# Values of two heads as one step of the last attention layer

**Trace summary.** The page is one execution under the profiler, slowest core; times in us unless marked ns, Lnnn a source line. Parts: engine busy times, 40 slices in busy tenths (PEclk is TensorE's granted clock), DMA queues, the critical chain, the costliest instruction groups (busy, mean ns, idle before and its releaser), DMA issues.

```text
span 2037.8 us, 28441 instructions
## 1 busy us (share of the span) xinstructions
PE 1515.4 (74%) x9958; PEld 1211.0 (59%) x9958; DVE 1008.0 (49%) x3000; ACT 859.4 (42%) x2466; POOL 400.1 (20%) x388
## 2 busy tenths in 40 slices
PE   5493968779777686887969678788686868878570
PEld 5392746657566474766757557575564747656560
DVE  4533665731546556523455766325466565144224
ACT  1131555643515455454325655525163564552220
POOL 2303051310010414100020432100205041000115
PEclk7696979889988898989969898899788988899795
DMA  8363000000000000000000000000000000000671
GB/s 351 120 235 142 1 1 1 1 1 1 0 3 9 1 1 1 1 1 0 1 11 1 1 1 1 1 1 1 11 1 1 1 1 1 1 1 1 203 218 56
DMA packets 36077, 70.50 MB, mean 35 GB/s; under 512 B 4960, under 2 KB 25056, under 8 KB 34912
## 3 DMA queue, kind: packets, MB, share of 16 engines
q1 hardware_dynamic: 23936, 58.32, 8.1%
q0 software_dynamic: 3072, 6.30, 0.9%
q10 hardware_dynamic: 8928, 4.07, 0.7%
HBM read 49.40 MB, written 19.27 MB: 34 GB/s over the span
## 4 chain that ended last, share of the span: by engine, by line
PE 55%; DVE 22%; ACT 9%; issue 6%; POOL 5%; DMA 2%; SPq 2%; ACTq 0%; DVEq 0%; POOLq 0%
PE P L593 50%; DVE scr L489 3%; PE P L845 2%; POOL scr L2239 1%; ACT opr L1291 1%; ACT scr L1392 1%; DVE tiny L1776 1%; DVE scr L1841 1%; PE P L827 1%; POOL rstd L2248 1%; DVE scr L1826 1%; DVE stats L1715 1%; DVE xall L1727 1%; PE P L700 1%; DVE tiny L1807 1%
## 5 line engine op out<-in xcount | busy, mean ns | idle before, releaser
L593 PE MATMUL P<-scr 128*128 128x64 f32 (+4 forms) x2112 | 262.9, 340 | 11.8 <-ACT scr L1392 8.2
L593 PE MATMUL P<-opr 128*128 128x256 f32 (+1 forms) x896 | 202.2, 323 | 54.1 <-ACT opr L1298 26.7
L593 PE MATMUL P<-scr,resident 128*128 128x256 f32 (+2 forms) x1200 | 236.8, 354 | 3.8 <-ACT scr L1234 3.8
L2248 POOL TENSOR_TENSOR rstd<-ve,const 128x2 f32<-128x2 f32 x64 | 45.6, 714 | 966.5 <-DVE ve L1721 956.4
L593 PEld LDWEIGHTS P<-scr,resident 128*128 128x128 f32 (+1 forms) x1200 | 203.2, 200 | 28.7 <-ACT scr L1234 4.4
L593 PEld LDWEIGHTS P<-scr 128*128 128x128 f32 (+2 forms) x2112 | 182.3, 152 | 62.0 <-issue 11.9
L593 PEld LDWEIGHTS P<-opr 128*128 128x128 f32 x896 | 153.9, 212 | 99.4 <-issue 77.4
L1858 DVE CUSTOM_DVE_ANT_0 scr<-P,const,tiny 128x128 f32<-128x128 f32 (+1 forms) x256 | 94.2, 414 | 96.1 <-PE P L593 95.6
L1354 ACT ACTIVATE scr<-scr,tiny 128x128 f32<-128x128 f32 (+1 forms) x256 | 113.8, 445 | 62.8 <-DVE tiny L1858 62.3
L593 PE MATMUL P<-resident,shT 128*128 128x512 f32 x192 | 109.5, 722 | 32.5 <-DVE scr L1826 19.4
L593 PE MATMUL P<-opr,constr 128*128 128x256 f32 x512 | 109.9, 311 | 29.8 <-DVE scr L1767 29.2
(11 more groups left out here) (233 smaller groups left out, 2802.4 us busy)
## 6 DMA issues: line engine op xcount, KB each, us to landing
resident<-in_l SPq DMA_DIRECT2D x39, 384.0 KB, 4.3
resident<-in_l SPq DMA_DIRECT2D x23, 578.0 KB, 6.6
rows<-resident SPq DMA_DIRECT2D x4, 2688.0 KB, 28.8
scr<-rows ACTq DMA_DIRECT2D x62, 64.0 KB, 4.2
rows<-scr SPq DMA_DIRECT2D x62, 64.0 KB, 4.1
resident<-in_l SPq DMA_DIRECT2D x1, 3114.0 KB, 10.9
resident<-in_l SPq DMA_DIRECT2D x1, 2816.0 KB, 18.1
small<-in_small SPq DMA_DIRECT2D x1, 2588.0 KB, 14.2
```

What stands on the lines that cost most here:

```text
L593: return pe.matmul(out_, lhsT, rhs, start=start, stop=stop)
L2248: g.tensor_tensor(rstd[s][:, :], ve[s][:, :], C("mhalf", 0, 2), ALU.pow).then_inc(rstd_ready[s], 1)
```

**Old kernel.**

| what | before |
|---|---|
| time, median of 3 runs (lowest to highest) | 2033.57 us (2032.06 to 2035.42) |
| time of the profiled execution | 2039.78 us |
| its span in the profile | 2037.8 us |
| PE busy | 1515.4 us, 74% |
| DVE busy | 1008.0 us, 49% |
| ACT busy | 859.4 us, 42% |
| share of PE in the chain that ended last | 55% |

**Computes.**

```python
q = jnp.einsum('btd,hdo->btho', query, W_Q)
k = jnp.einsum('btd,hdo->btho', query, W_K)
V = jnp.einsum('btd,hde->bthe', query, W_V)
q = jnp.tanh(q) * (PI / 4)
k = jnp.tanh(k) * (PI / 4)
cos_k, sin_k = (jnp.cos(k), jnp.sin(k))
cos_q, sin_q = (jnp.cos(q), jnp.sin(q))
cos_KV = jnp.cumsum(cos_k * V, axis=1)
sin_KV = jnp.cumsum(sin_k * V, axis=1)
heads = cos_q * cos_KV + sin_q * sin_KV
cos_K = jnp.cumsum(cos_k, axis=1)
sin_K = jnp.cumsum(sin_k, axis=1)
denom = cos_q * cos_K + sin_q * sin_K + EPS
heads = heads / denom
return jnp.einsum('deh,bthe->btd', W_O, heads)
```

**Patch.**

`l6_values` now makes both heads of a pair in one step, at odd h only, one step later than the first head of the pair had it. Its four products go first head, second head, first head, second head, where before each head's two products followed each other and the scores of the next head came between the heads. One signal a pair replaces one a head. In another layer (the second attention), the wait for the copied stacks moves from ahead of the first scores into the function that makes them.

```diff
@@ signals
-        ... l6_o ... = ... signal("l6_o", 16) ...
+        ... l6_o ... = ... signal("l6_o", 8) ...
@@ def l2_scores(s, i, j), PE
                     if j == 0:
+                        if i == 0:
+                            pe.wait_ge(st_in[s], st_in.at(c, 3))
                         pe.wait_ge(l2_qm[s], l2_qm.at(c, i))
@@ PE
-                def l6_values(s, h):
-                    p = h // 2
-                    pe.wait_ge(l6_atd[s], l6_atd.at(c, h))
-                    if p > 1 and h % 2 == 0:
+                def l6_values(s, p):
+
+                    pe.wait_ge(l6_atd[s], l6_atd.at(c, 2 * p + 1))
+                    if p > 1:
                         pe.wait_ge(l6_ot[s], l6_ot.at(c, p - 2))
-                    o, a = P[s][2 + p % 2][64 * (h % 2):64 * (h % 2) + 64, :], l6_at[s][:, h % 4, :]
-                    mm(o[:, 0:256], l6_v[s][:, 0, 64 * h:64 * h + 64], a[:, 0:256], True, False)
-                    mm(o[:, 128:256], l6_v[s][:, 1, 64 * h:64 * h + 64], a[:, 256:384], False, True).then_inc(l6_o[s], 1)
+                    for t in range(2):
+                        for h in (2 * p, 2 * p + 1):
+                            o, a = P[s][2 + p % 2][64 * (h % 2):64 * (h % 2) + 64, :], l6_at[s][:, h % 4, :]
+                            ins = mm(o[:, 128 * t:256], l6_v[s][:, t, 64 * h:64 * h + 64], a[:, 256 * t:256 + 128 * t], t == 0, t == 1)
+                    ins.then_inc(l6_o[s], 1)
@@ PE, order of the second attention
-                yield 25
-                pe.wait_ge(st_in[s], st_in.at(c, 3))
                 for j in range(4):
                     yield 25 + 1.7 * j
                     l2_scores(s, 0, j)
@@ PE, order of the last attention
                 for h in range(H3 + 2):
                     yield 367 + 2.2 * h
-                    if h > 1:
-                        l6_values(s, h - 2)
+                    if h > 1 and h % 2:
+                        l6_values(s, (h - 3) // 2)
                     if h < H3:
                         l6_scores(s, h)
@@ def l6_keep_o(s, p), ACT
-                    act.wait_ge(l6_o[s], l6_o.at(c, 2 * p + 1))
+                    act.wait_ge(l6_o[s], l6_o.at(c, p))
@@ def l6_causal(s, h), DVE
                     if h > 3:
-                        dve.wait_ge(l6_o[s], l6_o.at(c, h - 4))
+                        dve.wait_ge(l6_o[s], l6_o.at(c, (h - 4) // 2))
```

More of the change, by code:

```diff
@@ L464, in build @@
         l6_vp, l6_va = signal("l6_vp", 4), signal("l6_va", 4)
-        l6_qm, l6_a, l6_atd, l6_o, l6_ot = signal("l6_qm", 16), signal("l6_a", 16), signal("l6_atd", 16), signal("l6_o", 16), signal("l6_ot", 8)
+        l6_qm, l6_a, l6_atd, l6_o, l6_ot = signal("l6_qm", 16), signal("l6_a", 16), signal("l6_atd", 16), signal("l6_o", 8), signal("l6_ot", 8)
         l7_lg, l7_lgb, l7_pr = (signal(n) for n in ("l7_lg", "l7_lgb", "l7_pr"))
```

**Effect.** Run time went down by 2.4%.

| what | before | after |
|---|---|---|
| median (lowest to highest), same chip | 2034.49 us (2032.06 to 2038.42) | 1986.05 us (1984.34 to 1988.96) |
| ratio to before, 95% interval | | 0.9763 (0.9752 to 0.9775) |
| span of the profiled execution | 2037.8 us | 1983.4 us |
| first mask to first residual sum, in each turn | 41.8 us | 28.2 us |
| period of a pair of heads, both streams | 4.67 us | 2.82 us |

The account below looks back on a forecast made before the run. PE was taken as the bound in each turn's stretch of this attention layer. Overlapping values save 50 us, less 1.5 us lost in each of four turns, leaving 44 us: 1990 us predicted, range 1981 to 2006 us.

Parts of the forecast that it names:

- 58 ns a record over four column blocks: Another stage: 32 records of 256 elements take 1.86 us, against some 200 ns each here; so blocks overlap nearly fully.
- two halves would run side by side: In this layer's values: a pair of heads then costs about 0.79 us instead of 1.58 us.
- the scores at an unchanged 0.38 us: In steady state on PE: one head of one stream costs 0.38 us for its scores; no saving counted there.
- 64 times 0.79 us is 50 us: Values' saving over the four stretches: 8 pairs, 2 streams, 4 turns, at 0.79 us each.
- 1.5 us lost in each turn: Stretch ends: 1 us from last values already overlapping, 0.5 us from first steps and the uncovered last mask.
- The rival, that the first head's records block the second's and the time stays at about 2037 us,: PE's queue: halves serialise and empty even steps expose DVE's mask, about 2037 us; within 0.2% had chance 0.05.
- DVE's four masks, 2.4 us by the sum: DVE in this layer: four masks need about 2.4 us, below PE's need for a pair, so PE stays the bound.
- the 3.1 us of the forecast: PE's time for a pair of heads in both streams after the change, in this layer's steady state.
- the wait that moved in the second attention: Before another layer's first scores: it stands at the same place in PE's order and costs nothing.

**Why the prediction was right.**

The forecast was 1990 us, from a saving of 44 us; 1986.05 us and 48.4 us were measured. The mechanism was right; that the number is so close is in part luck, as one term was missing (some 9 us, below) and the medians saved 6 us less than the traces. The median of before less the 54.4 us of the traces would have been 1980 us, just under the forecast's range of 1981 to 2006 us. The whole picture is in the periods of a pair of heads in both streams, all read at a granted clock of 1.00:

| kernel | halves overlap | changes between values and scores | period |
|---|---|---|---|
| before | no | 8 | 4.67 us |
| both heads put through the same half | no | 4 | 4.10 us |
| the pair cut in two, PE kept busy ahead of the stretch | yes | 8 | 3.41 us |
| the change | yes | 4 | 2.82 us |
| the change with both streams' values side by side | yes | 2 | 2.55 us |

**Main cause: products of two halves of PE's columns run side by side once no full-width product stands between them.** The prediction read from another stage, 58 ns a record over four column blocks, that two halves would run side by side, so that a pair would cost what one head had cost, 0.79 us. The pair took 0.80 us. With the same products and grouping but both heads put through one half, a pair took 1.44 us and the kernel 2027.55 us, only 0.4% under before. Overlap takes 1.26 to 1.28 us off a period (4.67 to 3.41, 4.10 to 2.82); by the times it is about 40 of the 48 us.

**A second cause that the prediction did not name.** It counted the scores at an unchanged 0.38 us. But scores next to scores are cheaper: four scores of a period take 1.22 us after and 1.5 us before. By the table, each change between values (weights 128 by 64) and scores (128 by 128) costs about 0.14 us: four changes fewer are worth 0.57 us without overlap (4.67 to 4.10) and 0.59 us with it (3.41 to 2.82), and two more fewer 0.27 us (2.82 to 2.55). The number of signals does not explain this, as the last three kernels of the table have the same number, one a pair. The Trainium skill, "TensorEngine Tiling (Array Packing)", section "Key Properties", says that a change of the tiling mode drains the engine; these numbers agree, but no run here shows that it is a drain. Values and scores also differ in their type (two records a product against one), and no run changed the width of the weights alone. So the term of the sum that was off is the saving of a period: 64 times 0.79 us is 50 us, while 32 periods of 4.67 - 2.82 us are 59 us. The values' part came as forecast (3.16 to 1.60 us a period); what the sum put at nothing is the 0.28 us of the scores.

**The ends.** Forecast was 1.5 us lost in each turn, because the last values before the change overlapped already (16 records in 2.15 us) and the first steps cannot gain. Measured: 8 periods would give 14.8 us a turn, and the stretch gave 13.6 us, so 1.2 us were lost. That leaves 54.4 us in the traces and 48.4 us by the medians.

**The rival, that the first head's records block the second's and the time stays at about 2037 us,** did not happen, and for a reason that goes further than the prediction: with the pair kept but the products head by head again the kernel took 1990.11 us, ratio 0.9770 against 0.9763, and its trace shows the second head's first product starting ahead of the first head's second. Being neighbours, with no score between them, is what the products needed; alternating them was not needed.

**DVE and the moved wait.** DVE's four masks, 2.4 us by the sum and 2.05 us in the trace (1.49 us for three in a row, 0.56 us for one), stayed under a period that came down to 2.82 us, not the 3.1 us of the forecast. The time outside the stretches of this layer is 1870.6 us in both traces, so the wait that moved in the second attention cost nothing that shows.

**What to carry to other kernels.**

Products that use only part of PE's columns want neighbours on the other part: look for groups with a weight of 64 or 32 columns that are cut apart by full-width products, and read the gain from start to start of the groups, since the lengths overlap. Order the rest so that products of one weight shape stand together, 0.14 us for each change saved here. And look at the granted clock of a run before believing its time: cutting the pair in two was meant to cost 14 us and cost 99 us, and with PE kept busy ahead of the stretch the same cut was 91 us faster.

**What the runs showed of the hardware.**

PE did not start these products in the order of the program. The description of the kernel before says that an engine works strictly in that order; for the starts of these products it does not hold. With the pair in one step but its products head by head, all four 256-wide records of both heads started before the first 128-wide one, which stands second in the program. The Trainium skill, "TensorE: Matmul & The Clock Gate", Part 3 ("What overlaps and what doesn't"), says that products start and end strictly in the order of the program; for the starts of products in different column halves this trace shows otherwise, and the measurement decides.

The granted clock fell to 0.50 while PE had no work, in every kernel that left PE idle ahead of the stretch (after the change, PE was busy for 0.00 us of a 3 us window just ahead of its first scores). Before and after the change it was back at 1.00 within about 6 us of work; with the pair cut in two it stayed at 0.50 past the last of the values and scores, although PE counts as busy in 3.00 of 3.00 us there too. With filler products in the idle time it stayed at 1.00 and the same cut took 1994.23 us instead of 2085.02 us. What in the cut order kept the clock down is open: the busy time of the profile does not tell it.
